# A fused adaLN block: the readout's table cleared first, and the first chunk's normalise ahead of the modulation's gates

### Which function is being tuned?

```python
mod = (_silu(L0_c) @ L0_wmod).reshape(L0_c.shape[0], 6, 1, -1)      # c: 32 x 128
sa, ca, ga, sb, cb, gb = (mod[:, i] for i in range(6))
ga = (2 * (ga >= 0) - 1) * jnp.maximum(jnp.abs(ga), 0.25)
gb = (2 * (gb >= 0) - 1) * jnp.maximum(jnp.abs(gb), 0.25)
h = _layernorm(x, axis=-1) * (1 + ca) + sa                          # x: 32 x 256 x 128
x = x + ga * attn(h)
h = _layernorm(x, axis=-1) * (1 + cb) + sb
x = x + gb * ffn(h)

# attn(h), 32 states for each of 128 channels
xc, z = split(h @ in_proj_w.T + in_proj_b)
xs = silu(conv4(xc) + conv_b)
A = -jnp.exp(jnp.clip(A_log, -5.0, 2.0))
Bm, Cm = xs @ B_w.T + B_b, xs @ C_w.T + C_b
dt = jnp.clip(jax.nn.softplus(xs @ dt_w.T + dt_b), 0.001, 0.2)
for t in range(256):
    state = clip(state * exp(dt[t] * A) + dt[t] * B[t] * xs[t], -10, 10)
    y[t] = C[t] @ state
out = layernorm((y * silu(z)) @ out_w.T + out_b + h) * ln_g + ln_beta

# ffn(h): a shared gelu MLP and 8 experts, the 2 best of each token weighted by the softmax of their logits
```

### What was edited?

The memset of `c_diag` moves from turn -2 to the front of VectorE's program. VectorE's moments and normalise of chunk 0 move from turn -2 to a place ahead of the operations on the modulation's product, with the clip of `neg_a` between them. GpSimd starts its turns when the constants are set, no longer when `started` is raised, and waits for `started` ahead of the scaling of chunk 0. ScalarE waits for a higher count of `set_up` ahead of its exponential of `neg_a`. The helpers `moments` and `normalise` are moved, not changed.

```diff
--- before.py
+++ after.py
@@ -346,6 +346,9 @@
             macros(sp, body, loop_to=CH - 4)
             sp.wait_ge(stored, MOVES * CH)
 
+        CONSTS = 3 + 1 + 3
+        CLIPPED = 3 + 1 + 5 + E + 1
+
         @block.gpsimd
         def _(pool):
             nc.gpsimd.memset(ident[:, :], 0.0).then_inc(ident_set, 1)
@@ -358,7 +361,7 @@
                 nc.gpsimd.affine_select(out=row_mask[:, :], in_=row_mask[:, :], compare_op=ALU.not_equal, fill=1.0,
                                         base=-i * ROWS, pattern=[[-1, ROWS]], channel_multiplier=1).then_inc(diag_set, 1)
             pool.wait_ge(diag_set, P // ROWS + 1)
-            pool.wait_ge(started, 1)
+            pool.wait_ge(set_up, CONSTS)
 
             def settle():
 
@@ -402,6 +405,8 @@
                     if k == 14 and norm:
 
                         q = c + 2
+                        if c == -2:
+                            settle()
                         pool.wait_ge(xn_done, (NT + 1) * (q + 1))
                         nc.gpsimd.tensor_tensor(h[:, :, :], h[:, :, :], scale_a[:, :, :].broadcast_to([P, NT + 1, D]),
                                                 ALU.mult).then_inc(h_scaled, 1)
@@ -511,7 +516,7 @@
                     act.dma_start(dst, src).then_inc(params_in, 16)
             act.wait_ge(params_in, 16 * len(params))
             nc.scalar.activation(cond[:, :], cond[:, :], ACT.Silu).then_inc(cond_ready, 1)
-            act.wait_ge(set_up, 2)
+            act.wait_ge(set_up, CLIPPED)
             nc.scalar.activation(neg_a[:, :], neg_a[:, :], ACT.Exp).then_inc(a_exp, 1)
             act.wait_ge(started, 1)
 
@@ -634,13 +639,12 @@
         @block.vector
         def _(dve):
             nc.vector.memset(x_in[:, NT, :], 0.0).then_inc(set_up, 1)
-            dve.wait_ge(params_in, 16 * len(params))
-            nc.vector.tensor_scalar(neg_a[:, :], neg_a[:, :], -5.0, 2.0, ALU.max, ALU.min).then_inc(set_up, 1)
+            nc.vector.memset(c_diag[:, :, :], 0.0).then_inc(diag_clear, 1)
             nc.vector.memset(edge[:, 0, :], 1.0).then_inc(set_up, 1)
             dve.wait_ge(diag_set, P // ROWS + 1)
             nc.vector.tensor_reduce(group_mask[:, :], row_mask[:, :].rearrange("p (a b) -> p b a", b=BQ),
                                     mybir.AxisListType.X, ALU.add).then_inc(set_up, 1)
-            dve.wait_ge(set_up, 4)
+            dve.wait_ge(set_up, 3)
             nc.vector.memset(edge[:, 0, CH - 1:CH], 0.0).then_inc(set_up, 1)
             nc.vector.memset(eps_t[:, :], EPS).then_inc(set_up, 1)
             nc.vector.memset(minus_half[:, :], -0.5).then_inc(set_up, 1)
@@ -650,9 +654,30 @@
             for e in range(E):
                 nc.vector.memset(iota_e[:, 0, e:e + 1], float(e)).then_inc(set_up, 1)
             n = 4 + 1 + 5 + E
+            def moments(src, bn, mv, tiles, mv_done):
+
+                for j in range(tiles):
+                    nc.vector.bn_stats(bn[:, j, :], src[:, j, :])
+                nc.vector.drain()
+                for j in range(tiles):
+                    nc.vector.bn_aggr(mv[:, j, :], bn[:, j, :]).then_inc(mv_done, 1)
+
+            def normalise(dst, src, mv, rstd, tiles, done):
+
+                for j in range(tiles):
+                    nc.vector.tensor_scalar(dst[:, j, :], src[:, j, :], mv[:, j, 0:1], rstd[:, j:j + 1],
+                                            ALU.subtract, ALU.mult).then_inc(done, 1)
+
+            dve.wait_ge(x_loaded, LOADS)
+            moments(x_in, bn1, mv1, NT + 1, mv1_done)
+            dve.wait_ge(params_in, 16 * len(params))
+            nc.vector.tensor_scalar(neg_a[:, :], neg_a[:, :], -5.0, 2.0, ALU.max, ALU.min).then_inc(set_up, 1)
             dve.wait_ge(a_exp, 1)
             nc.vector.tensor_scalar(neg_a[:, :], neg_a[:, :], -1.0, None, ALU.mult).then_inc(set_up, 1)
             n += 1
+
+            dve.wait_ge(rstd1_done, 1)
+            normalise(h, x_in, mv1, rstd1, NT + 1, xn_done)
 
             dve.wait_ge(mod_ready, 1)
             sa, ca, ga, sb_ = (up_ps[0][:, i * D:(i + 1) * D] for i in range(4))
@@ -682,20 +707,6 @@
             def settle():
 
                 dve.wait_ge(started, 1)
...
@@ -849,16 +860,14 @@
                         if later or q >= 1:
                             dve.wait_ge(work_full, work_count("turn2", c - 1))
                         normalise(h2, x2, mv3, rstd3, NT, n2_done)
-                    if k == 9 and norm:
+                    if k == 9 and norm and c > -2:
                         dve.wait_ge(x_loaded, LOADS * (c + 3))
                         moments(x_in, bn1, mv1, NT + 1, mv1_done)
                     if k == 15 and post:
                         full("logits", c)
                         nc.vector.tensor_copy(lg[:, :, :], work[:, 0:NT * E].rearrange("p (j e) -> p j e", e=E))\
                           .then_inc(work_read, 1)
-                    if k == 10 and not later and c == -2:
-                        nc.vector.memset(c_diag[:, :, :], 0.0).then_inc(diag_clear, 1)
-                    if k == 13 and norm:
+                    if k == 13 and norm and c > -2:
                         q = c + 2
                         dve.wait_ge(rstd1_done, q + 1)
                         if later or q >= 1:
```

More of the change, by code:

```diff
@@ L684, in settle @@
                 dve.wait_ge(started, 1)
[L686 to L698, removed]
             def full(name, c):
```

### Where does the old version spend its time?

How to read it: one execution, slowest core, us unless ns; L and a number is a source line. 1 busy time by engine, 2 the same in 40 slices (tenths; PEclk the granted TensorE clock), 3 DMA queues, 4 the chain that set the end, 5 groups by cost and what they waited for, 6 DMA issues and landing times.

```text
span 1405.1 us, 34910 instructions
## 1 busy us (share of the span) xinstructions
PE 1311.9 (93%) x13972; PEld 980.2 (70%) x13972; DVE 980.3 (70%) x2372; ACT 825.3 (59%) x1667; POOL 723.0 (51%) x619
## 2 busy tenths in 40 slices
PE   2489899999999999999999999999999999999986
PEld 1267677778677777767777777767777776777655
DVE  3287877777777777777777777777777777777531
ACT  2773647556756756576765656676575557661332
POOL 2634354626466563637557363646646364623353
PEclk9999989999999999999999999999999999999999
DMA  3000000000000000000000000000000000000000
GB/s 113 16 1 10 9 9 9 17 2 17 9 9 17 10 17 2 19 7 16 10 9 18 9 17 2 17 9 9 17 9 18 2 9 9 9 9 9 9 8 8
DMA packets 31457, 18.48 MB, mean 13 GB/s; under 512 B 4800, under 2 KB 30912, under 8 KB 31040
## 3 DMA queue, kind: packets, MB, share of 16 engines
q1 hardware_dynamic: 30000, 15.58, 3.9%
q10 hardware_dynamic: 1296, 0.68, 0.2%
HBM read 12.05 MB, written 4.19 MB: 12 GB/s over the span
## 4 chain that ended last, share of the span: by engine, by line
PE 85%; DVE 6%; ACT 5%; issue 2%; POOL 1%; DMA 0%; ACTq 0%; DVEq 0%; POOLq 0%
PE work L1034 19%; PE up_ps L1047 18%; PE scan_ps L934 15%; PE scan_ps L954 15%; PE y_ps L973 9%; PE work L980 3%; DVE state L733 2%; DVE scan_ps L724 2%; ACT decay L538 1%; PE work L1009 1%; PE work L1019 1%; ACT L626 1%; PE work L1002 1%; PE work L1026 1%; PE work L1012 1%
## 5 line engine op out<-in xcount | busy, mean ns | idle before, releaser
L538 ACT ACTIVATE decay<-dt,neg_a 128x256 f32<-128x256 f32 x1024 | 418.5, 496 | 2.8 <-DVE dt L817 2.4
L724 DVE TENSOR_TENSOR scan_ps<-scan_ps,state 128x512 f32<-128x512 f32 x512 | 331.4, 692 | 111.5 <-PE scan_ps L934 110.8
L491 POOL TENSOR_TENSOR acc<-acc,scaled 128x512 f32<-128x512 f32 x128 | 163.1, 1274 | 435.6 <-DVE scaled L748 432.1
L733 DVE TENSOR_SCALAR state<-scan_ps 128x512 f32<-128x512 f32 x512 | 330.0, 686 | 61.8 <-PE scan_ps L954 61.7
L548 ACT ACTIVATE hid<-up_ps 128x512 f32<-128x512 f32 x288 | 168.9, 597 | 337.6 <-PE up_ps L1047 336.5
L934 PEld LDWEIGHTS scan_ps<-ident,decay 128*128 128x128 f32 x2048 | 236.5, 144 | 96.4 <-issue 55.0
L934 PE MATMUL scan_ps<-ident,decay 128*128 128x128 f32 x2048 | 284.6, 280 | 16.2 <-ACT decay L538 10.4
L1034 PE MATMUL work<-wd_sb,hid 128*128 128x128 f32 x2304 | 282.5, 276 | 4.6 <-DVE scaled L748 3.9
L1047 PE MATMUL up_ps<-h_t,wu_sb 128*128 128x512 f32 x576 | 277.8, 606 | 2.9 <-ACT hid L548 2.9
L1034 PEld LDWEIGHTS work<-wd_sb,hid 128*128 128x128 f32 x2304 | 269.5, 192 | 12.2 <-issue 5.5
L954 PE MATMUL scan_ps<-dtx_tok,b_rows 32*128 32x128 f32 x4096 | 233.8, 298 | 19.5 <-DVE scan_ps L724 18.9
(11 more groups left out here) (118 smaller groups left out, 1028.9 us busy)
## 6 DMA issues: line engine op xcount, KB each, us to landing
x_in<-in_x SPq DMA_DIRECT2D x64, 64.0 KB, 2.0
x_res<-in_x SPq DMA_DIRECT2D x64, 64.0 KB, 2.1
out_y<-acc SPq DMA_DIRECT2D x64, 64.0 KB, 1.8
wu_sb<-in_wu SPq DMA_DIRECT2D x1, 1152.0 KB, 6.6
wd_sb<-in_wd SPq DMA_DIRECT2D x1, 1152.0 KB, 8.9
hid<-in_wmod ACTq DMA_DIRECT2D x1, 384.0 KB, 4.8
x_in<-in_x SPq DMA_DIRECT2D x16, 16.0 KB, 1.8
in_w_sb<-in_in_w SPq DMA_DIRECT2D x1, 128.0 KB, 2.3
```

Of the source, the lines that this page charges most:

```text
L491: nc.gpsimd.tensor_tensor(acc[:, :, :], acc[:, :, :], scaled[:, e % 2, :].rearrange("p (j d) -> p j d", j=NT), ALU.add).then_inc(acc_step, 1)
L538: nc.scalar.activation(decay[:, groups, n, :], dt[:, tokens].rearrange("p (g b) -> p g b", b=BQ), ACT.Exp, scale=neg_a[:, n:n + 1]).then_i ...
L724: nc.vector.tensor_tensor(half_of(i), half_of(i), rows_of_state(k + 1, i), ALU.mult).then_inc(decayed, 1)
L733: nc.vector.tensor_scalar(rows_of_state(k, i), half_of(i), -CLIP, CLIP, ALU.max, ALU.min).then_inc(state_done, 1)
```

### What were the times without the change?

| what | us |
|---|---|
| device time, median of 3 runs | 1406.33 (1405.46 to 1407.42) |
| the profiled execution | 1407.21, its span 1405.1 |
| last of the parameter loads landed | 9.38 |
| product of the modulation complete | 12.71 |
| first transpose of the scan (L934) begins | 60.41 |
| TensorE busy, from 60.4 us to 100 us | 35.95 of 39.60 |
| TensorE busy, from 100 us to the end | 1260.76 of 1305 |
| TensorE busy, over the span | 1311.9 (93%) |
| VectorE, ScalarE, GpSimd busy, over the span | 980.3, 825.3, 723.0 |

### Did it help?

| | before | after |
|---|---|---|
| device time, median (lowest to highest) of 10 runs each, us | 1406.3 (1402.76 to 1408.72) | 1402.25 (1400.77 to 1404.2) |
| the profiled execution, its span, us | 1407.21, 1405.1 | 1402.11, 1400.2 |
| h of chunk 0 ready, us | 26.97 | 22.94 |
| first transpose of the scan, us | 60.41 | 56.45 |

The account below looks back on a forecast made before the run. The prediction took a chain of waits ahead of the scan, ending for this change at h of chunk 0, as the bound; h at 22.4 instead of 26.97 us gives 1406.3 - 4.5 = 1401.8 us, range 1399.9 to 1403.6.

Parts of the forecast that it names:

- The table's clearing: VectorE ahead of the scan: moved to about 1 us it costs nothing; before, normalise waited 2.6 us for it.
- The landing of x: Load of x ahead of the moments: issued at 6.87 us, landing estimated at 10.6 us.
- the gain of 4.5: Whole kernel: h of chunk 0 ready at 22.4 us against 26.97, a gain of 4.5 us.
- From moments to inverse root: Chunk 0, behind the load of x: start of moments to end of inverse root takes 3.21 us.
- Normalise: VectorE, chunk 0, behind the inverse root: takes 1.19 us and ends at 15.1 us.
- The gates: VectorE behind normalise: start 2.4 us later than the product allows and end at 19.2 us.
- GpSimd's two operations on h behind the gates: GpSimd, chunk 0, after the gates: 0.07 + 1.53 + 0.08 + 1.53 us, finishing h at 22.4 us.
- The rest depends on h and moves with it: Everything behind h: hangs on it by dependences, not fixed times, so the 4.5 us shift reaches the end whole.
- The way to slower: Sixteen scan chunks: transfers and engines meet differently, 0.5 us more each gives 1410 us; slower by over 0.2%: 0.02.

### Why was the prediction right, and which of its terms were off?

- **The main cause.** The kernel takes 4.05 us less by the medians (1406.3 to 1402.25) because h of chunk 0 is ready 4.03 us sooner (26.97 to 22.94 us), and the scan with it (60.41 to 56.45). The moments and the inverse root now follow the landing of x instead of the gates, and normalise follows the inverse root at once. With moments and normalise moved alone, and the table cleared late, the scan starts 4.34 us sooner than before, and the kernel takes 1402.11 us: the whole gain. With the table moved, the moments ahead and normalise left behind the gates, the scan starts 5.03 us sooner, so it is the early moments and inverse root that bring it.
- **The table's clearing.** The prediction said that in the first microseconds it costs nothing. For VectorE the trace shows it: the clearing runs from 1.80 to 5.27 us, and VectorE then has 4.22 us of idle time left before x lands. It also said that normalise had waited 2.6 us for it. With the clearing moved alone the scan starts 2.25 us sooner, and the kernel takes 1404.55 us, 1.9 less. But this is no part of the sum of the whole change: once normalise stands ahead of the gates, a clearing left in its old place falls into GpSimd's work on h, and costs nothing. The prediction didn't split the gain by moves, and a reader who adds the moves' own gains, 2.25 and 4.34, gets 6.6 where 4.0 are to be had.
- **The landing of x** was put at 10.6 us and was 11.02. This is the mis-sized term, 0.4 of the half microsecond by which the gain of 4.5 was too high. In the kernel before the same transfer had taken 3.8 us from its issue at 6.87, which is a landing at 10.66, so the estimate was good for the kernel that it was made from. The transfer took 3.8 us too in the kernel that clears the table late, and 3.9 to 4.3 in the four that clear it early. So it may be that the early clearing, which the prediction put at nothing, costs up to 0.4 us by way of the load; one profile of each kernel doesn't show it.
- **From moments to inverse root** 3.21 us were forecast; it was 14.26 - 11.04 = 3.22. Normalise, forecast at 1.19, took 1.37: its row of before was short because its first piece took 0.17 us, behind the clearing, where the others took 0.34. That is another 0.2. The prediction's own pieces, 10.6 + 3.21 + 1.19, give 15.0 and not the 15.1 that it went on with, which takes 0.1 of this back.
- **The gates** were to start 2.4 us late and take 4.1; they started 2.5 us behind the completed product and took 4.1 (15.59 to 19.72). With normalise behind the gates the scan starts 1.07 us sooner still in the trace, so their delay was a real cost, though the times of the two kernels, 1401.36 and 1402.25 us, don't part them. GpSimd's two operations on h behind the gates, forecast at 3.2 us, took 3.2.
- **The rest depends on h and moves with it.** The scan's first transpose moved by 3.96 of 4.03 us, and the lead was 4.9 us in turn 14. What comes on top of 4.0 arises ahead of 239 us, in the stretch in which the granted clock falls in every profile, and isn't shown to come from the change: between runs with the same mean granted clock, 0.992, the difference is 3.9 us.
- **The way to slower**, another meeting of transfers and engines in each chunk, didn't happen: from turn 2 to turn 14 the lead changed by 0.4 us in twelve turns.
- On the early clearing beside the loads, the Trainium skill, "SBUF — State Buffer", section "SBUF: two separate sides", says that an engine's access and a DMA can't slow each other. The loads under way during the clearing agree: that of `dt_b_sb`, issued at 3.07 us, took 2.2 or 2.3 us in all six kernels, with and without the clearing beside it. The later landings neither bear it out nor contradict it. The modulation's operands landed at 9.38 and 9.40 us in the two kernels that clear the table late, and at 9.40, 9.45, 9.61 and 9.79 in the four that clear it at 1.80, a spread that the clearing, the same in all four, doesn't account for; and the last part of x took longer in all four.

### What carries over to other kernels?

Two delays that lie one behind the other on the same engine don't give their sum when both are taken away; ask for each what would end the wait if the other were gone already. When work is moved ahead in an in-order queue, look at what now stands behind it: here moments ahead brought the gain, and normalise ahead cost 1 us of it in the trace, because the gates behind it waited for the landing of x and for another engine's inverse root. A gain in front of a loop that is held by one engine arrived whole here: 3.96 us at the scan's start, 4.05 by the medians. Landmarks in each turn show that none is given back, but a single profile carries its own loss of clock into every landmark behind it: with only the table moved it said 5.1 us where the runs said 1.9. So read the gain ahead of the first fall of the clock, and hold it against the medians.

### What did the runs show of the hardware?

- Some VectorE operations on on-chip memory stretched beside GpSimd's. In the kernel in which GpSimd no longer waits for the gates, with GpSimd's TENSOR_TENSOR on h running (1.53 us each), a TENSOR_SCALAR of 128 x 128 took 0.93 us in place of 0.22 and a SCALAR_TENSOR_TENSOR with both inputs in that memory 1.64 in place of 0.29, each ending 0.08 to 0.14 us behind a GpSimd operation, while those that read the matmul accumulators at the same time (16.63, 16.94 us), the second of them with its other input in on-chip memory, kept their 0.28 and 0.29. The Trainium skill, "SBUF — State Buffer", section "SBUF: two separate sides", puts it down to a pair of ports that the two engines share and that one of them holds for a whole instruction; the trace agrees, with the two ends beside GpSimd's. It cost 2 us of the 3.3 that the earlier scaling gave to h. The clearing of the table wasn't stretched: left in its old place behind the new order it took 3.47 us beside GpSimd's operations on h, as it did elsewhere.
- TensorE ran at its lower level, 1.2 GHz, in front of the scan, although the profile prints a granted clock of 1.00 there for two of the six kernels. From 22 to 30 us it prints 1.00 for the kernel before and the changed one, and 0.50 for the other four; but in those two the trace's records of the clock begin only at 66 and 60 us, and a stretch without a record is printed as 1.00. The matmuls tell the level. One step's eight transposes in the kernel before, at the scan's start, in a fall that is on record (0.50, 1.2 GHz) and behind it (1.00, 2.4 GHz):

```profile
60.41 1.97 PE L934 MATMUL scan_ps<-ident,decay 128*128 128x128 f32 x8 [10.41 <-ACT decay L538]
...
120.89 1.97 PE L934 MATMUL scan_ps<-ident,decay 128*128 128x128 f32 x8
...
125.85 1.04 PE L934 MATMUL scan_ps<-ident,decay 128*128 128x128 f32 x8
```

  The first took as long as those at 0.50. So the product of h and in_w took 2.07 or 2.08 us in all six kernels ahead of the scan, whatever was printed, and 1.12 us in the changed kernel at 60.31. From h ready to the scan's first transpose it took 33.43 to 33.51 us in five of the six (in the sixth, other waits set the scan's start). The mean granted clock over the whole execution is 0.99 in the two profiles without these records and 0.974 to 0.976 in the other four. The 41 to 48 us at half speed in front, 0.015 to 0.017 of the span, account for the difference.
